# A four-layer graph network on one core: the relation table built inside the turns of the third GRU stage, attention put on the gathered rows, a sorting job spread over two passes

**Trace summary.** One profiled execution on the slowest core, in us unless ns is written; L12 is line 12 of the kernel. 1 busy time (PEld: TensorE's weight loads), 2 busy tenths in 40 slices (PEclk: granted clock), 3 DMA queues, 4 the chain that ended last, 5 costly groups with the idle time before them and its releaser, 6 DMA issues. The chain is left out here.

```text
span 7358.9 us, 77597 instructions
## 1 busy us (share of the span) xinstructions
PE 4638.2 (63%) x13618; PEld 3095.6 (42%) x13618; DVE 3774.0 (51%) x12448; ACT 573.1 (8%) x1354; POOL 5111.9 (69%) x5370
## 2 busy tenths in 40 slices
PE   4555554666667878787766666566665665666665
PEld 3333333444444666665444444222443443444444
DVE  6666663666666666665555544322343334333334
ACT  1000002000002222221200000221000001000000
POOL 6777773777773777777477777157777775777774
PEclk5555555555557565655755555789555555555555
DMA  4333331222221121111122222034222222121111
GB/s 131 102 102 102 101 102 45 70 72 72 74 72 49 51 51 51 51 51 49 47 53 52 53 53 53 19 137 178 53 52 53 53 52 54 52 52 53 52 53 47
DMA packets 261666, 490.59 MB, mean 67 GB/s; under 512 B 95678, under 2 KB 155229, under 8 KB 254798
## 3 DMA queue, kind: packets, MB, share of 16 engines
q0 software_dynamic: 168352, 331.24, 18.5%
q1 hardware_dynamic: 89768, 155.65, 6.0%
q10 hardware_dynamic: 3350, 1.61, 0.1%
HBM read 408.55 MB, written 81.20 MB: 67 GB/s over the span
## 5 line engine op out<-in xcount | busy, mean ns | idle before, releaser
L623 PE MATMUL ps<-G,M 128*128 128x128 f32 (+1 forms) x10000 | 3681.2, 476 | 2260.4 <-DMA G<-h_rows,ix_src 1171.8
L536 POOL DMA_INDIRECT G<-h_rows,ix_src x4168 | 4014.2, 963 | 1487.4 <-issue 1029.9
L623 PEld LDWEIGHTS ps<-G,M 128*128 128x128 f32 x10000 | 2456.9, 307 | 3478.5 <-issue 2272.9
L1026 DVE TENSOR_TENSOR HNA<-HNA,ps 128x128 f32 (+1 forms) x3328 | 955.5, 287 | 1608.2 <-PE ps L623 1594.9
L1006 DVE TENSOR_SCALAR M<-irow,rel,w_l 128x128 f32<-128x128 f32 x3328 | 1182.6, 358 | 267.2 <-issue 243.0
L536 POOL DMA_INDIRECT G<-t_rows,ix_t x832 | 786.7, 946 | 253.8 <-issue 193.7
L1026 DVE TENSOR_TENSOR HTA<-HTA,ps 128x129 f32 x840 | 243.4, 290 | 584.9 <-PE ps L623 584.5
L623 PE MATMUL ps<-sorting 128*128 128x128 f32 x1568 | 471.3, 400 | 65.7 <-ACT sorting L1477 63.2
L623 PEld LDWEIGHTS ps<-sorting 128*128 128x128 f32 x1568 | 390.2, 305 | 83.2 <-issue 82.5
L1026 DVE TENSOR_TENSOR X<-X,ps 128x128 f32 x832 | 238.3, 286 | 319.7 <-PE ps L623 313.5
L1477 ACT ACTIVATE sorting<-sorting,pk 128x128 f32<-128x128 f32 x784 | 250.7, 390 | 754.2 <-DVE sorting L1186 748.4
(11 more groups left out here) (229 smaller groups left out, 1965.9 us busy)
## 6 DMA issues: line engine op xcount, KB each, us to landing
G<-h_rows,ix_src POOLq DMA_INDIRECT x4168, 2.5
t_rows<-G SPq DMA_DIRECT2D x52, 1024.0 KB, 3.9
HTA<-in_edge_attr_n SPq DMA_DIRECT2D x50, 500.0 KB
HTA<-in_edge_attr SPq DMA_DIRECT2D x50, 500.0 KB
sorting<-q_flat SPq DMA_DIRECT2D x49, 392.0 KB, 3.7
G<-t_rows,ix_t POOLq DMA_INDIRECT x832, 2.5
h_rows<-HS SPq DMA_DIRECT2D x39, 256.0 KB
h_rows<-HNA SPq DMA_DIRECT2D x26, 256.0 KB
```

What stands on the lines that cost most here:

```text
L536: return nc.gpsimd.indirect_dma_start(to, None, table, bass.IndirectOffsetOnAxis(ap=ix, axis=0))
L623: return nc.tensor.matmul(dst, lhsT, rhs, start=start, stop=stop, skip_group_check=True)
L1026: V.tensor_tensor(to, to, ps[:, u % SLOTS, 0:n], ALU.add).then_inc(s_add, 1)
```

**Starting point.**

- time, median of 3 runs: 7363.0 us (7355.66 to 7365.75)
- the profiled execution: 7361.59 us, span 7358.9 us
- GpSimd busy: 5111.9 us, 69%
- TensorE matmul busy: 4638.2 us, 63%
- VectorE busy: 3774.0 us, 51%
- ScalarE busy: 573.1 us, 8%
- granted TensorE clock, mean: 0.554 of full

**Reference program.**

```python
def _gru_cell(m, h, w_ih, w_hh, b_ih, b_hh):
    gi = m @ w_ih.T + b_ih
    gh = h @ w_hh.T + b_hh
    i_r, i_z, i_n = jnp.split(gi, 3, axis=1)
    h_r, h_z, h_n = jnp.split(gh, 3, axis=1)
    r = jax.nn.sigmoid(i_r + h_r)
    u = jax.nn.sigmoid(i_z + h_z)
    n = jnp.tanh(i_n + r * h_n)
    return (1.0 - u) * n + u * h

def _L2_gnn_ref(vfts, adjs, rels, ...):
    h = jax.nn.relu(erps @ attn_w1 + attn_b1)      # erps: both end nodes and the attributes of an edge
    alphas = jax.nn.sigmoid(h @ attn_w2 + attn_b2)
    w_rel = (comp @ weight.reshape(B, D_NODE * D_OUT)).reshape(R, D_NODE, D_OUT)   # R = 16 relations
    srcs_dense = jnp.einsum('nd,rdo->rno', vfts, w_rel)
    srcs = alphas[rels] * srcs_dense[rels, src]    # alphas of the first 16 edges only
    vrps = vrps.at[dst].add(srcs)
    ...
    return jax.nn.relu(vrps)

h = relu(layernorm(x));  x = x + L2(h, ...)        # so L2 waits for L1's last GRU cell
```

**Modification.** The table is built inside the turns of the third GRU stage, four turns behind the rows it needs, four tiles to a turn, and for 49 tiles instead of 52. Each matmul of 512 columns has a PSUM bank; two banks are used in turn, VectorE copies the even ones and ScalarE the odd ones. The layer norm's output is taken up one turn later than before. The table holds no attention any more: in each of the 26 rounds of L2's pass VectorE makes a coefficient per edge (two products over 32x16 and a reduction), and ScalarE multiplies each gathered tile of 128x128 by it before TensorE reads it. `order` runs over 54% of the steps of two passes, four of its seven parts beside L1's second pass and three beside its third; VectorE's code of both passes is unrolled. GpSimd's writes of the sorted pieces move into the turns of the second (5 each) and third GRU stage (13 each).

```diff
...
+HALF = NRD // 2
...
+PASS_PLACE = PASS_L1
+PASS_ORDER = {PASS_L1 + 1: (0, 4), PASS_L1 + 2: (4, NB)}
...
-SCT = {G0: 0, G1: 0, G2: 0}
+SCT = {G0: 0, G1: 5, G2: 13}
+
+
+def tile_at(step):
+
+    t = step * 2 * TB // (HALF * RD)
+    return t if (step + 1) * 2 * TB // (HALF * RD) > t else None
...
-        t_rows = dram("t_rows", (NP * R, D))
+        t_rows = dram("t_rows", (BLK * P * R, D))
...
+        def table_parts(i, c0, c1):
+
+            for c in range(c0, c1):
+                t = i * GN + c // 4
+                if t < BLK:
+                    yield t, c % 4
+
+
+        PARTS = ((0, 4), (4, 10), (10, 16))
...
             t_out = t_rows.rearrange("(t p r) d -> p t (r d)", p=P, r=R)
-            with sp.Fori(0, NT // 2) as i:
-                for q in range(2):
-                    for h in range(2):
-                        sp.wait_ge(s_te[h], 1 + i * 2 + q + 1)
-                    sp.dma_start(t_out[:, bass.ds(2 * i + q, 1), :].rearrange("p t c -> p (t c)"), t_buf[q]) \
-                        .then_inc(s_ts[q], 16)
+
+            def table_out(h):
+                def step(i):
+                    for t in range(i * GN + 2 * h, min(BLK, i * GN + 2 * h + 2)):
+                        for e in range(2):
+                            sp.wait_ge(s_te[e], 1 + 2 * (t + 1))
+                        sp.dma_start(t_out[:, t, :], t_buf[t % 2]).then_inc(s_ts[t % 2], 16)
+                return step
+
+            def rows_out(i):
+                sp.wait_ge(s_hg, b("ln", G2) + i + 1)
+                sp.dma_start(rows_of[:, i * GN:(i + 1) * GN, :], HG[:]).then_inc(s_hst, 16)
...
-                if PASS_L1 + l == PASS_ORDER:
+                if PASS_L1 + l in PASS_ORDER:
+                    done = PASS_ORDER[PASS_L1 + l][1]
                     pool.wait_ge(s_zd, 16)
-                    pool.wait_ge(s_cix, NB)
-                    pool.wait_ge(s_part, 2 + NB)
+                    pool.wait_ge(s_cix, done)
+                    pool.wait_ge(s_part, 2 + done)
...
-                    scatter(SCT[ph])
                     if per["ln"][ph]:
                         deviation(ph, i)
+                    scatter(SCT[ph])
...
-                    pe.wait_ge(s_g[u], 16 * (k * NRD + r + 1))
+                    if k == PASS_L2:
+                        pe.wait_ge(s_gs, s + 1)
+                    else:
+                        pe.wait_ge(s_g[u], 16 * (k * NRD + r + 1))
...
+                t = tile_at(rr * RD + u)
+                if t is None:
                     return
-                if u % B4 == 0:
+                part, c = divmod(t, TB)
+                if isinstance(i, int) and 2 * i + part >= NB:
+                    return
+                j = i * (2 * TB // B4) + t // B4
...
+            def ordered_half(k, h, i):
+                for rr in range(HALF):
+                    one_round(k, h * HALF + rr, D, lambda r, u, rr=rr: order(i, rr, u))
...
-                elif k == PASS_ORDER:
-                    with pe.Fori(0, TURNS) as i:
-                        for rr in range(TURN):
-                            one_round(k, i * TURN + rr, D, lambda r, u, i=i, rr=rr: order(i, rr, u))
-                    for rr in range(NRD - TURNS * TURN):
-                        one_round(k, TURNS * TURN + rr, D, lambda r, u, rr=rr: order(TURNS, rr, u))
+                elif k == PASS_L1 + 1:
+                    with pe.Fori(0, 2) as i:
+                        ordered_half(k, i, i)
                 else:
-                    gather_pass(k, 0, NRD, D)
+                    for h in range(2):
+                        ordered_half(k, h, 2 + h)
                 added((k + 1) * S)
...
                     pe.wait_ge(s_hg, b("ln", G2) + i + 1)
-                    pe.wait_ge(s_a10, b("a10", G2) + i)
-                    turn(6, lambda j: HG[:, j, :], s_a9)
-
-                unrolled([(0, gru_gates), (1, gru_back)] + ([(2, next_in)] if l == LAYERS - 1 else []))
+                    pe.wait_ge(s_a7, b("a7", G2) + min(NG, i + 3))
+                    turn(5, lambda j: HG[:, j, :], s_a9)
+
+                def table(part):
+
+                    def step(i):
+                        pe.wait_ge(s_a10, b("a10", G2) + i + 1)
+                        for t, c in table_parts(i, *PARTS[part]):
+                            pe.wait_ge(s_te[1 - c % 2], 1 + 2 * t + c // 2)
+                            mm(bank(6 + c % 2), HT[:, t * P:(t + 1) * P], big[:, c * BANK:(c + 1) * BANK]) \
+                                .then_inc(s_tm, 1)
+                    return step
+
+                if l < LAYERS - 1:
+                    unrolled([(0, gru_in), (0, gru_gates), (1, gru_back)])
+                else:
+                    unrolled([(1, gru_back), (0, gru_in), (4, table(0)), (0, gru_gates), (4, table(1)),
+                              (3, next_in), (4, table(2))])
...
-            pe.wait_ge(s_a10, b("a10", N2))
-            for t in range(NT):
-                for h in range(2):
-                    pe.wait_ge(s_te[h], 1 + t)
-                for c in range(4):
-                    last = mm(bank(4 * (t % 2) + c), HT[:, t * P:(t + 1) * P], big[:, c * BANK:(c + 1) * BANK])
-                last.then_inc(s_tm, 1)
-            for h in range(2):
-                pe.wait_ge(s_te[h], 1 + NT)
...
+            V.tensor_copy(rl[:], two[:, 2, 0:S])
...
+                t = tile_at(rr * RD + u)
+                if t is None or 2 * i + t // TB >= NB:
+                    return
+                j = i * (2 * TB // B4) + t // B4
+                if t % B4 == 1 and j + 1 < ET // B4:
                     dve.wait_ge(s_pm, 1 + j)
-                    places(j + 1, (u // B4 + 1) % 2)
-                t = rr * RD + u
+                    places(j + 1, (t // B4 + 1) % 2)
...
-                elif k == PASS_ORDER:
-                    with dve.Fori(0, TURNS) as i:
-                        link.turn(i, 6)
-                        for rr in range(TURN):
-                            one_round(k, i * TURN + rr, RD, *args, lambda r, u, i=i, rr=rr: order(i, rr, u))
-                    link.leave(TURNS, 6)
...
-                elif l == LAYERS - 1:
-                    gather_pass(k, 0, R, *args, relation)
-                    link.leave(R, B)
-                    gather_pass(k, R, NRD, *args)
                 else:
-                    gather_pass(k, 0, NRD, *args)
+                    def order_and_relation(r, u, k=k):
+                        order(PASS_ORDER[k][0] // 2 + r // HALF, r % HALF, u)
+                        if k == PASS_L1 + 2:
+                            relation(r, u)
+
+                    for r in range(NRD):
+                        one_round(k, r, RD if r < NRD - 1 else RD - LEAD, *args, order_and_relation)
+                    link.leave(1, link.k)
...
+                def table_even(part):
+                    def step(i):
+                        for t, c in table_parts(i, *PARTS[part]):
+                            if c % 2 == 0:
+                                dve.wait_ge(s_tm, 4 * t + c + 1)
+                                dve.wait_ge(s_ts[t % 2], 16 * (1 + t // 2))
+                                V.tensor_copy(t_buf[t % 2][:, c * BANK:(c + 1) * BANK], bank(6)).then_inc(s_te[1], 1)
+                    return step
...
                 if l < LAYERS - 1:
-                    unrolled([(0, gru), (1, rows_copy(ph))])
+                    unrolled([(0, gru_n), (0, gru_h), (1, rows_copy(ph))])
                 else:
-                    unrolled([(0, gru), (1, gru_x)])
+                    unrolled([(4, table_even(0)), (1, gru_x), (0, gru_n), (4, table_even(1)), (0, gru_h),
+                              (4, table_even(2))])
...
-            for r in range(R):
-                ins = V.tensor_scalar(big[:, r * D:(r + 1) * D], big[:, r * D:(r + 1) * D], alpha[:, r:r + 1],
-                                      None, ALU.mult)
-            ready(ins)
             link.leave(1, link.k)
 
-            with dve.Fori(0, NT // 2) as i:
-                for q in range(2):
-                    dve.wait_ge(s_tm, i * 2 + q + 1)
-                    dve.wait_ge(s_ts[q], 16 * (1 + i))
...
+            def attention(r):
+
+                at = bass.ds(r * RD, RD)
+
+                def over(t):
+                    return t.rearrange("p (s r) -> p s r", s=1).broadcast_to((P, RD, R))
+                link(V.tensor_tensor(by_rel, lanes(rl[:, at], P, R), over(srow[:, 0:R]), ALU.is_equal))
+                link(V.tensor_tensor(by_rel, by_rel, over(alpha[:]), ALU.mult))
+                V.tensor_reduce(a_l[:, at], by_rel, AX.X, ALU.add).then_inc(s_aw, 1)
+
+            def attention_ahead(r0):
+                def extra(r, u):
+                    if u == 8 and not (isinstance(r, int) and r + 1 >= NRD):
+                        link.turn(r - r0, 2)
+                        attention(r + 1)
+                return extra
+
+            attention(0)
+            link.leave(1, link.k)
...
-            gather_pass(PASS_L2, 0, KEY3_AT, *args)
```

(189 more changed lines are left out.)

4 lines of the change are left out of this document (removed).

**Predicted.** The passes were taken as bound by GpSimd's gathers, one every 1.25 us, with the change acting mostly between two passes. Savings of 170 + 5 - 10 = 165 us gave 7198 us, range 7145 to 7255.

**Effect.** The edit saved 2.4% of the run time.

The changed kernel takes 7185.84 us (median of 4 runs, 7181.12 to 7188.23) against 7362.3 us: a ratio of 0.9761, 95% interval 0.9744 to 0.9777. That is 176.5 us less; the forecast was 165 less.

What follows compares the result with a forecast made beforehand.

Steps and rivals of the forecast that it cites:

- whether GpSimd's writes fit into the new turns: In the GRU turns: GpSimd's scatters, 16 us a turn, fit.
- its 170 us: Between L1's third pass's last gather and L2's first: 330 us instead of 500, so 170 saved.
- The prediction's way to a slower kernel: On 832 steps, ScalarE's product or its slot write delays each gather 0.22 us, 183 in all: about 7381 us; slower 0.03.
- 12.5 us for a turn without table work: Third GRU stage: turns fall from about 16 us with the norm taken up a turn later; four take 50.
- 24.5 with it: Third GRU stage, turns with table work: table 15 us, GRU products 7.5, stalls around the tanh 2; nine turns take 220.
- The forecast of 330 us: L1's third pass to L2's: 50 for four turns, 220 for nine, 50 for three mostly table turns, 10 for the last tile.
- 15 and 9.5: A turn with table work: 16 table matmuls take TensorE 15 us; GRU products 7.5 and tanh stalls 2 come on top.
- -5 forecast: Order job spread over L1's second and third pass: as many one-hots stretch gathers as before, 5 us off.
- +10 forecast: L2's pass: VectorE's coefficients can stretch GpSimd's gathers, 10 us added.

**Why the prediction was right, and where its steps were not.**

The time (7185.8 us against 7198 forecast) was right, with the stretch named that it came from. Several steps behind it were wrong or incomplete.

**Main cause.** The gain of 176.5 us lies between the last gather of L1's third pass and the first of L2's: 500.4 us before, 323.9 after. It came from taking work off that stretch in three places: GpSimd's writes moved into the GRU turns together with a table no longer held by its copies, a shorter GRU turn, and the table laid over the turns. The runs price them in the order in which they were added. About 80 us come from lifting two bounds that ended together: the table's serial turns of matmul and copy, and GpSimd's 224 writes, 283 us in a row, which ended 0.54 us before the first gather. With the table alone sped up in the kernel before (3.5 us a tile instead of 5.1) the time was 7365.2 us, no different; with 130 of the writes moved into the GRU stages as well it was 7288.4, and that stretch 420.2 us. About 54 us lie between this and the changed kernel with its table after the turns (366.5 us, time 7226.9). GRU turns of 11.5 us instead of 15.4 carry nearly all of it: with VectorE's old order put back the stretch was 417.9 us, 51 longer. And 43 us (323.9 against 366.5) come from laying the table over the turns, where TensorE's granted clock is 0.97 and it is busy 184 of 200 us (4700 to 4900). In another order the three shares could come out differently.

**The writes: the step that was missing.** The prediction asked only whether GpSimd's writes fit into the new turns. It did not see that they were a bound of the old stretch, and that its 170 us would not exist without moving them. With all 224 put back behind the stage the changed kernel took 7435.0 us in its single execution, 249 more, although its table was stored at 4930.1 as before; the first gather followed the last write at 5192.4. The prediction's way to a slower kernel was the product on each gathered tile; this was the real one.

**The turn: right size, wrong cause.** I forecast 12.5 us for a turn without table work and 24.5 with it; measured were 12.1 and 23.9. But I put the shorter turn down to the norm's output being taken up one turn later. In the changed kernel with its table after the turns, where a turn took 11.5 us, undoing that gave turns of 11.3 us and a time of 7223.6 against 7226.9, no slower. With VectorE's order put back instead (gate first, then the residual sum and the norm of the turn before) the turns were 15.3 us and the time 7278.7. So the short turn needs VectorE's new order, and not the longer distance. In the kernel before, whose turn took 15.4 us (I had read about 16 from its rows), ScalarE waited 6.2 us in every turn for GpSimd's power (the inverse root in the norm), and GpSimd had waited for the norm's statistics, which VectorE made last in the turn. The old order in the new layout lengthened the turn by another wait, for a shared PSUM bank, and the new order alone in the kernel before was not run, so how the 3.9 us of that kernel's turn divide stays open. The granted clock moved with the turn: 0.74 before, 0.84 with turns of 11.5 us, 0.72 with the old order put back.

**The sum of the stretch: two errors that cancel.** The forecast of 330 us was 50 for four turns without table work, 220 for nine with it, 50 for the rest of the table and 10 for its last tile. Measured were 48.3 us for the four turns and 23.9 us a turn with table work (over eight), which makes some 215 for nine. The 11.5 us between the last gather and the first turn's gate were not in the sum. The rest of the table and its last tile took some 49 us instead of 60. That the total came within 6 us is in part luck.

**The table's own pace: hidden in the sum.** The kernel before, with four banks for a tile and each tile no longer waiting for the copies of the one ahead, and with 130 writes in the GRU stages, stored a tile every 3.44 us (51 intervals, 4861.8 to 5037.4). The new code, with one bank per matmul, two banks in turn and the table after the turns, needed 4.02 us (192.8 us for 48 intervals), where I had priced a tile at about 3.7 (four products of 0.93 us). In the trace TensorE's weight loads for the table waited 88.0 us for copies with two banks in turn, and 1.5 us with four for a tile; no run changed the banks alone. So the new layout is slower per tile, by 0.58 x 49 = 28 us. The attention off the path and three tiles fewer give about as much back: with VectorE's old order and the table after the turns that stretch is 417.9 us, against 420.2 in the kernel before with both bounds lifted. In a turn with table work, 16.1 us of table at that pace (an estimate) leave 7.8 for the rest, where I had 15 and 9.5.

**The sorting job: -5 forecast, -11 measured.** L1's second and third pass together took 11.0 us less. The mechanism was right: GpSimd's gathers are stretched beside VectorE's work on large operands, and a pass is as long as its gathers. That the number of stretched gathers would stay was wrong. Gathers of over 0.97 us, counted on the timeline, were 255 in the one pass of before, 81 and 108 in the two of after; the excess of these passes over the plain pass of 1037.5 us was 53.4 us before and 15.5 + 26.9 after. Why a pass with half the density of one-hots suffers less per one-hot was not tested. One such place in the kernel before:

```profile
3057.67 1.82 DVE L1192 TENSOR_TENSOR gate<-ccol,starts 128x1600 f32<-128x1600 f32 x1
3057.78 2.53 POOL L536 DMA_INDIRECT G<-h_rows,ix_src  x1 [0.30 <-issue]
...
3059.61 1.83 DVE L1193 TENSOR_TENSOR gate<-gate,jump 128x1600 f32<-128x1600 f32 x1
...
3060.62 1.64 POOL L536 DMA_INDIRECT G<-h_rows,ix_src  x1 [0.30 <-issue]
3061.47 1.82 DVE L1194 TENSOR_REDUCE cix_f<-gate 128x32 f32<-128x1600 f32 x1
...
3062.56 0.94 POOL L536 DMA_INDIRECT G<-h_rows,ix_src  x1 [0.30 <-issue]
```

A gather of 0.94 us took 2.53 beside a product with two operands in SBUF and 1.64 beside the next such product, and 0.94 again beside a reduction of the same size with one. The Trainium skill, "SBUF — State Buffer", section "SBUF: two separate sides", says that VectorE and GpSimd share one pair of ports as an exclusive lock, held for a whole instruction, and names VectorE instructions with two SBUF inputs among those that take it, against a GpSimd instruction that reads SBUF. This trace agrees in kind: the gather, whose row numbers `ix_src` lie in SBUF, grew by 1.59 us beside an instruction of 1.82 us.

**L2's pass: +10 forecast, +8.9 measured, mostly for another reason.** I charged it to VectorE's coefficients. In the kernel before with the table's wait relaxed and 130 writes in the GRU stages, which has no coefficients, the median gather of this pass is already 952 ns instead of 944 and the pass 1053.4 us instead of 1047.7. In the changed kernel with all writes after the stage, which has the coefficients, the median is 944 and the pass 1049.6. So the coefficients and ScalarE's product cost about 2 us, and some 6 appear only in kernels with writes in the GRU stages; these are differences of single traces. The total was near the forecast by luck. ScalarE's product itself, 402 ns a tile, hid below the gather's 1.25 us as forecast.

**What to carry to other kernels.**

When a stretch ends on one engine, look at what that engine itself did last: a queue that goes from its own last instruction to the next within half a microsecond was never waiting long, whatever else ended at the same time. Two bounds that end together hide each other, so speeding one gives nothing and is no proof that it is free; lift both. In a pipelined turn, order each engine's work so that what another engine needs soonest is asked for first; here that decided between turns of 15.3 and 11.5 us, and a longer distance between stages gave nothing.

**What the runs showed of the hardware that was not expected.**

GpSimd's indirect gathers of L2's pass lasted 952 ns at the median in all five kernels that had writes in the GRU stages, and 944 in all three that had all of them after the third. The eight kernels agree without exception, over 832 gathers each, and L3's pass of the changed kernel is back at 944. Since the gathers bound the pass, 8 ns each are 6 to 7 us. Writes ahead of a pass are not enough to cause it: all five kernels also issued 65 writes in the turns just ahead of L1's third pass, and its gathers stayed at 944. The cause stays open.
